# Division at tile 14, projection at tile 15, the queries' third parts made in the first chunk of an image, and the loops over images written out

**Profiler page.** One profiled execution on the slowest core, in us unless ns is written; L12 is line 12 of the kernel. 1 busy time (PEld: TensorE's weight loads), 2 busy tenths in 40 slices (PEclk: granted clock), 3 DMA queues, 4 the chain that ended last, 5 costly groups with the idle time before them and its releaser, 6 DMA issues.

```text
span 1415.2 us, 38266 instructions
## 1 busy us (share of the span) xinstructions
PE 1158.0 (82%) x12441; PEld 788.0 (56%) x12441; DVE 896.2 (63%) x2136; ACT 673.7 (48%) x1867; POOL 579.8 (41%) x1278
## 2 busy tenths in 40 slices
PE   3799999455989788878979897988888888969893
PEld 3455555353656465555656664655556555646561
DVE  2422222696868577667757685867577677858682
ACT  2100000602665566555646565666556565646662
POOL 3000000500637265444545472736365454626371
PEclk8799999655999898878878897988798889989996
DMA  9200000242565466737473655556475737464662
GB/s 254 54 33 32 32 33 34 81 106 41 123 125 147 94 158 132 159 85 164 107 149 98 141 133 107 144 101 166 76 175 125 162 84 161 110 131 116 125 149 60
DMA packets 142490, 159.51 MB, mean 113 GB/s; under 512 B 29952, under 2 KB 119888, under 8 KB 142040
## 3 DMA queue, kind: packets, MB, share of 16 engines
q1 hardware_dynamic: 141432, 153.13, 47.0%
q0 software_dynamic: 864, 3.90, 0.9%
HBM read 86.09 MB, written 70.47 MB: 111 GB/s over the span
## 4 chain that ended last, share of the span: by engine, by line
PE 55%; DMA 18%; DVE 13%; issue 8%; SPq 4%; POOL 1%; ACT 1%; DVEq 0%; POOLq 0%; ACTq 0%
PE PS L1088 14%; PE PS L1194 10%; PE PS L1157 9%; DMA area<-mcol 8%; DMA sums<-packed 7%; PE PS L1178 5%; PE PS L1100 5%; PE PS L1204 4%; PE PS L1171 4%; DVE bias L941 3%; DVE area L983 3%; PE PS L1141 3%; DVE S L1004 2%; SPq L488 2%; DMA area<-x 2%
## 5 line engine op out<-in xcount | busy, mean ns | idle before, releaser
L578 POOL TENSOR_TENSOR halves<-masked 128x96 f32<-128x96 f32 (+1 forms) x512 | 202.7, 396 | 493.4 <-DVE masked L1015 492.9
L1157 PE MATMUL PS<-area 97*128 97x48 bf16 (+1 forms) x4112 | 257.8, 211 | 67.4 <-issue 37.3
L1004 DVE TENSOR_TENSOR S<-PS,bias 128x384 f32<-128x384 f32 (+1 forms) x513 | 283.4, 553 | 43.6 <-PE PS L1157 27.5
L761 ACT ACTIVATE S<-S 128x384 f32<-128x384 f32 (+1 forms) x512 | 269.1, 536 | 81.8 <-DVE S L1004 43.2
L1194 PE MATMUL PS<-S,VT 128*36 128x96 f32 (+1 forms) x4096 | 299.9, 273 | 9.9 <-ACT S L761 9.9
L754 ACT ACTIVATE VT<-PS 128x128 f32<-128x128 f32 x449 | 125.6, 280 | 359.2 <-PE PS L1141 356.1
L1157 PEld LDWEIGHTS PS<-area 97*128 97x128 bf16 x4112 | 186.6, 105 | 160.2 <-issue 91.0
L1194 PEld LDWEIGHTS PS<-S,VT 128*36 128x36 f32 x4096 | 180.9, 121 | 160.7 <-issue 92.0
L1015 DVE TENSOR_TENSOR masked<-PS,cst 128x192 f32<-128x192 f32 (+1 forms) x512 | 181.5, 355 | 102.3 <-PE PS L1194 95.9
L994 DVE TENSOR_REDUCE mcol<-PS 128x6 bf16<-128x480 f32 (+2 forms) x297 | 181.3, 611 | 98.7 <-PE PS L1178 98.7
L1088 PE MATMUL PS<-area 128*128 128x392 f32 x576 | 191.6, 495 | 3.9 <-DVE area L883 3.9
(11 more groups left out here) (87 smaller groups left out, 1141.7 us busy)
## 6 DMA issues: line engine op xcount, KB each, us to landing
k_parts<-area SPq DMA_DIRECT2D x204, 168.0 KB, 3.0
area<-k_parts SPq DMA_DIRECT2D x33, 1008.0 KB, 7.8
q_parts<-area SPq DMA_DIRECT2D x204, 98.0 KB, 2.2
area<-q_parts SPq DMA_DIRECT2D x66, 294.0 KB, 7.6
xa<-x_mid SPq DMA_DIRECT2D x18, 392.0 KB, 4.9
late<-x_mid SPq DMA_DIRECT2D x17, 392.0 KB, 6.9
out<-area SPq DMA_DIRECT2D x17, 392.0 KB, 5.9
den<-sums SPq DMA_DIRECT2D x66, 98.0 KB
```

Of the source, the lines that this page charges most:

```text
L578: nc.gpsimd.tensor_tensor(h, m[:, :, 0:2, :], m[:, :, 2:4, :], ALU.add).then_inc(s["half"], 1)
L761: nc.scalar.activation(S[:, n % 4, 0:cols], S[:, n % 4, 0:cols], ACT.Exp).then_inc(s["probs"], 1)
L1004: nc.vector.tensor_tensor(S[:, n % 4, 0:cols], PS[:, SCORE + n % 2, 0:cols], bias[:, at:at + cols], ALU.add).then_inc(s["biased"], 1)
L1157: last = mm(PS[:, SCORE + n % 2, cols * g:cols * (g + 1)], key_rows[a][0:PEAK_ROW + 1, g, key:key + 128], query_rows[a][0:PEAK_ROW + 1, g, ...
```

**Old kernel.**

- median of 3 runs: 1418.45 us (1417.29 to 1420.87)
- the profiled execution's own time: 1416.97 us
- its span: 1415.2 us
- busy: PE, DVE, ACT, POOL: 1158.0, 896.2, 673.7, 579.8 us
- instructions in the trace: 38266
- mean granted clock of TensorE: 0.849
- DMA queue of the data: 153.13 MB, 47.0% of 16 engines
- DMA queues of the instructions: 1.80 MB and 0.69 MB

**Computes.**

```python
# x: (16, 28, 28, 128) float32
x = x + grouped_conv3x3(group_norm(x), W)          # 32 groups of 4 channels
x = x + neighbourhood_attention(group_norm(x))     # 16 heads of 8, window 7x7
# attention: qkv = x @ w_qkv + b_qkv; for each query the 49 keys of the 7x7 window
# clipped to the image: softmax(q.k / sqrt(8) + rpb[head, dh, dw]) @ v, then @ w_proj + b_proj
```

**Patch.** The division moves from tile 12 to tile 14. The projection's two matmuls, which stood at tiles 13 and 14, both stand at tile 15. The second part of the queries is copied at step 11 in place of 14, and their third part is made at steps 14 and 15 in place of 17 and 18 (a step counts the tiles of an image's two chunks from 0 to 31). In the odd chunk SyncE's program stores the queries' third part before it collects the denominators, and fills the next query rows before it spreads the reciprocals. Every hardware loop over images becomes a loop of Python, so that its body stands in the program once for each iteration, and every wait compares with a constant.

```diff
@@ -320,9 +320,9 @@
         def wait(eng, name, k, j=None, each=None):
-            k += CREDIT.get(name, 0)
-            assert k >= 0 if j is None else k > 0, (name, k)
-            eng.wait_ge(s[name], k if j is None else j * (each or EACH[name]) + k)
+            k += CREDIT.get(name, 0) + (0 if j is None else j * (each or EACH[name]))
+            assert k >= 0, (name, k)
+            eng.wait_ge(s[name], k)
         ident, group = cst[:, C_ID:C_ID + 128], cst[:, C_GROUP:C_GROUP + 128]
...
@@ -340,7 +340,7 @@
         PROJECTED = {0: (KEY, 0), 1: (KEY, 1), 3: (Q, 0), 5: (Q, 1), 26: (VAL, 0), 28: (VAL, 1)}
-        MISC_PROJECT, MISC_TURN = 13, 24
+        MISC_PROJECT, MISC_TURN = 15, 24
         SPREAD_FROM = 10
...
@@ -352,12 +352,12 @@
             return [h for n, heads in split[1 - a if late else a].items() for h in heads if (n < SPREAD_FROM) == late]
-        FIRST_BANK, RECIPROCAL, NORMALIZE, NEXT_IMAGE, RESIDUAL = 1, 6, 12, 30, 20
+        FIRST_BANK, RECIPROCAL, NORMALIZE, NEXT_IMAGE, RESIDUAL = 1, 6, 14, 30, 20
         K_PIECE, Q_PIECE = CHUNK_KEYS // 2, CHUNK_Q
         LEAD = {3: ("k", 0), 5: ("k", 1), 7: ("q", 0)}
-        SECOND = {8: ("k", 0), 10: ("k", 1), 14: ("q", 0)}
+        SECOND = {8: ("k", 0), 10: ("k", 1), 11: ("q", 0)}
         REST = {4: ("k", 0), 5: ("k", 1), 6: ("k", 2), 7: ("k", 3), 8: ("q", 0), 9: ("q", 1)}
-        THIRD = {10: ("k", 0), 11: ("k", 1), 12: ("k", 2), 13: ("k", 3), 17: ("q", 0), 18: ("q", 1)}
+        THIRD = {10: ("k", 0), 11: ("k", 1), 12: ("k", 2), 13: ("k", 3), 14: ("q", 0), 15: ("q", 1)}
         def misc_project(c):
...
@@ -507,16 +507,16 @@
             wait(sp, "scores", 1)
-            with nc.sync.Fori(0, IMAGES // 2) as j:
+            for j in range(IMAGES // 2):
                 for c in range(4):
                     i = c // 2
                     if c % 2:
                         store_keys(j, i + 1, True)
+                        store_queries(j, i + 1, True)
                         collect_denominators(j, c)
-                        store_queries(j, i + 1, True)
                         fill_keys(j, c + 1)
+                        fill_queries(j, c + 1)
                         spread_reciprocals(j, c)
-                        fill_queries(j, c + 1)
                         move_maxima(j, c + 1, False)
...
@@ -810,7 +810,7 @@
                         step = n + TILES * (c % 2)
-                        if n == MISC_PROJECT + 2:
+                        if n == MISC_PROJECT:
                             keep_projection(j, c)
...
@@ -1225,7 +1225,7 @@
             score_tile(None, 0, 1)
-            with nc.tensor.Fori(0, IMAGES // 2) as j:
+            for j in range(IMAGES // 2):
                 for c in range(4):
...
@@ -1234,8 +1234,9 @@
                             patch_scores(j, c + 1, n - FIRST_BANK)
-                        if MISC_PROJECT <= n < MISC_PROJECT + 2:
-                            project_out(j, c, n - MISC_PROJECT)
+                        if n == MISC_PROJECT:
+                            for g in range(2):
+                                project_out(j, c, g)
                         step = n + TILES * (c % 2)
```

More of the change, by code:

```diff
@@ L400, in _ @@
             sp.dma_start(bproj[:, :], b_proj.rearrange("(p o) -> p o", o=1)).then_inc(s["loaded"], 16)
-            with nc.sync.Fori(0, IMAGES // X_RING - 1) as j:
+            for j in range(IMAGES // X_RING - 1):
                 for b in range(X_RING):
@@ L625, in _ @@
             pool.wait_ge(s["init"], INITS)
-            with nc.gpsimd.Fori(0, IMAGES // 2) as j:
+            for j in range(IMAGES // 2):
                 for c in range(4):
@@ L645, in _ @@
             nc.scalar.activation(scratch[:, 0:1], scratch[:, 0:1], ACT.Copy).then_inc(s["warm"], 1)
-            with nc.scalar.Fori(0, IMAGES // X_RING) as j:
+            for j in range(IMAGES // X_RING):
                 for b in range(X_RING):
@@ L804, in _ @@
             spread_too(None, 1, spread_for(SPREAD_TOO, 1, False))
-            with nc.scalar.Fori(0, IMAGES // 2) as j:
+            for j in range(IMAGES // 2):
                 for c in range(4):
@@ L846, in _ @@
             nc.vector.tensor_copy(identb[:, :], ident).then_inc(s["init"], 1)
-            with nc.vector.Fori(0, IMAGES // 2) as j:
+            for j in range(IMAGES // 2):
                 for b in range(2):
@@ L1061, in _ @@
             pe.wait_ge(s["const_in"], 16)
-            with nc.tensor.Fori(0, IMAGES // X_RING) as j:
+            for j in range(IMAGES // X_RING):
                 for b in range(X_RING):
```

**Predicted.** TensorE was taken to run almost without a gap in attention, except at chunk ends (SyncE's queue) and the loop's back edge. 1418 - 37 - 6 - 32 - 8 = 1335 us, range 1300 to 1365 us.

**After the run.** Faster: a run takes 3.4% less time than it did.

The changed kernel takes 1371.5 us (median of 3 runs, 1365.4 to 1371.95) against 1418.45 us: a ratio of 0.9658, 95% interval 0.9619 to 0.9696, that is 47 us less. The profiled execution took 1371.95 us, with a span of 1370.1 us.

What follows compares the result with a forecast made beforehand.

Steps and rivals of the forecast that it cites:

- The back edges of the attention's loop: Attention loop's back edge: 7 gaps where TensorE waits only for instructions; writing the loop out removes them whole, 37 us.
- the clock: TensorE's clock: if it stays up because its gaps close, the time falls below 1310 us.
- The convolution's edges: Convolution loop: the same instruction gap at its back edge, 5.6 us, taken off as 6 us.
- The odd chunk: End of odd chunk: query fill leaves the broadcasts-to-maxima stretch, 3.3 us; less the projection's 1.3, 2 us an image, 32 us.
- The projection's half behind the maxima: After odd chunk: projection's first half runs after the scores waiting for the maxima, not in idle time; costs about 1.3 us.
- The even chunk: Division wait in even chunks: tile 14 brings more spreads ahead of the division than tile 12; 0.5 us an image, 8 us.
- The rival, instruction fetch that cannot keep up with straight code: All 32 chunks: each stalls 3 us for instructions, other terms nothing, 1471 us; slower by over 0.3% given 0.05.

**Why the prediction missed: the loops' sum came out right, the moves' was 40 us too large.**

Forecast were 1335 us, in a range of 1300 to 1365 us: 43 us from the written-out loops and 40 us from the moves of work. Measured were 1371.5 us. The main cause of the 47 us is the loops: written out alone they brought the kernel from 1417.9 to 1373.4 us, 44.5 us, and all the moves on top of that changed nothing outside the noise (ratios to the kernel before of 0.9687, 0.9658 to 0.9716, without them, and 0.9658, 0.9619 to 0.9696, with them). With the hardware loops kept, the same moves made the kernel 15 us slower, so counted in that order the loops gave 61 us and the moves took 15 us of it. In neither order did the moves bring anything.

**The back edges of the attention's loop, forecast 37 us: right in kind, a little small.** Each edge stopped TensorE for 4.93 to 5.80 us with nothing to wait for but instructions, 37.3 us in all, and an image with an edge took 6.26 us longer than one without, 44 us for seven. The edge stops the other engines too, ScalarE for 5.29 us at the same place, and in each of the seven gaps the queues of the instructions move 32 KB, beginning 2.0 to 2.9 us after its start. Of the 6.26 us, 5.4 us are idle time of TensorE, and its matmuls take 0.9 us longer: from an image's first scores to its even reciprocal the mean granted clock was 0.72 with an edge and 0.85 without, and around the edge at 999 us it stood at 1.2 GHz, the lower of its two levels, from 989.8 to 1010.3 us. The forecast named the clock only as a way to less than 1310 us; over the whole kernel its mean went from 0.849 to 0.859.

The Trainium skill, page "Runtime: NRT & Kernel Launch", section "Instruction fetch mechanics", says that a taken branch to a target outside the fetched window forces a fetch and a stall, while straight code is streamed. By that rule the trace agrees on both sides, with those gaps before, and none among the large waits of the kernel with the loops alone.

**The convolution's edges, forecast 6 us: nothing came, and there was nothing.** The 5.6 us read as a gap for instructions belong to the weight loads and not to the matmuls, and 4.0 us of them are the wait for VectorE under another name: in the changed kernel the same gap is put down to VectorE with 3.9 us, and the other 1.6 us are there still. The matmuls' own wait is 3.9 us before and 3.8 us after, and the attention's first scores start at 344.4 us, not 344.6. So it is luck that the loops' 43 us come so near to the measured 44.5 us: one term was too small by about what the other had in excess.

**The odd chunk, forecast 2 us an image, 32 us: this step failed, in size and in mechanism.** It read the query fill as a load that could be taken out of the stretch between broadcasts and maxima. The stretch from the maxima's issue to the next scores did shrink by 2.0 us (5.08 against 7.09 us). But the fill now stands ahead of the reciprocals, which every later step of that chain waits for, and with it put back behind them the kernel took 1367.1 us: the order of the fill is worth nothing, as the reciprocals then came back in 4.3 us and not 7.9 (means of 16). What was really won, by the same run, is about 2.2 us an image from reciprocal to issue (7.65 against 9.84 us), which goes together with a key fill issued 3.2 us ahead of the reciprocals and not 1.0 us, and the query fill ahead of the reciprocals spends it again. The projection's half behind the maxima goes with a segment from those scores to the next reciprocal that is 1.0 us longer (17.93 to 18.93 us); 1.3 had been counted. So 1 us an image is left of the forecast 2.

The Trainium skill, page "DMA: Bandwidth & Descriptors", section "Queues, rings and completion order", says that on each DMA engine descriptors are consumed in ring order. The trace agrees: the same 24.5 KB of reciprocals took 4.3 us in the mean with the query fill behind them and 7.9 us with it ahead, and 9.1 us where both fills went out closer ahead of them.

**The even chunk, forecast 0.5 us an image won: 1 us an image was lost, and this is the larger miss.** The forecast took off the wait for the division and put nothing in its place. The wait did go, all but the one at the program's end, but the stretch between an image's two reciprocals grew from 27.43 us with the loops alone to 28.42 us. It was 28.4 to 28.8 us in each kernel with the late division and projection, and 27.7 and 28.2 us in the two with both at their old tiles. In that stretch of the changed kernel TensorE waits 2.72 us for ScalarE, 53.4 us in all with the short waits: ScalarE copies the queries' second part at step 11 in place of 14, and stands still there until GpSimd has its first part's remainder ready. The prediction never looked at this. But the wait needs both moves: the long one is gone with the copy back at step 14, and also with division and projection back, and in the first case the wait for the division returns and the stretch stays at 28.50 us. That kernel took 1361.4 us, 10 us less than the whole change, and gained them in other stretches; why is open.

By these stretches the moves' account closes: 1 us an image won in the odd chunk and 1 us lost in the even one, where 2 and 0.5 us of gain had been counted.

**The moves as independent terms: they aren't.** With division and projection back at their old tiles and all else as changed, the kernel took 1396.0 us, 24.5 us more. With the second part back as well it took 1408.6 us. So, starting from the loops alone at 1373.4 us: the earlier third parts with SyncE's new order +35 us, division and projection later -47 us, the second part earlier +10 us, together -2 us. These differences are between medians of two sessions on the chip, whose kernels before differ by 3 us. The forecast counted the division's move for next to nothing. It is worth much, but only because of the other move: with the new order the broadcasts are in so late that an early division stood waiting for them for 7.0 and 7.7 us in these two kernels. The second part's price even changes its sign: at step 11 it cost 10 us with the late division and gained 12.6 us with the early one.

**The rival, instruction fetch that cannot keep up with straight code: fell.** With the loops alone an image took 62.28 us, no more than an image of before without a back edge, 62.47 us.

Left open: with the hardware loops kept, the same moves made the kernel 15 us slower (1432.7 against 1417.9 us), and with the loops written out they cost nothing. An image without an edge is 0.55 us longer there, and an edge costs 6.7 us in place of 6.3; its gap is 6.2 us in the mean, against 5.3 us. Why is not shown.

**What to carry to other kernels.**

Where a chain through one DMA queue sets the pace, price a reordering over the whole chain: here a large fill that was moved away from one small urgent transfer was paid for by the small one that it then preceded. Moves that feed one chain are to be costed as a set, not as a sum: here one and the same copy cost or gained 10 us by where another move had been put. A wait that vanishes is worth nothing until the stretch that held it is shorter, so measure the stretch and not the wait. Gaps that the trace puts down to nothing were of two kinds here: those that stood once in each iteration, on several engines at once, were the loop's back edge, and writing the loop out took them away whole; those that ended with the landing of a DMA were a wait that the trace had not named.

**What the hardware showed that was not expected.**

The back edge costs more than its gap: 6.26 us an image against 4.93 to 5.80 us of standing still, the rest being matmuls at the lower granted clock. Writing out the loops did not raise the traffic of instructions: 1.64 and 0.51 MB after, 1.80 and 0.69 MB before, for 33536 and 38266 instructions in the trace. And the time of one and the same 24.5 KB transfer varied from 3.7 to 9.9 us over the odd chunks of all kernels, with the fills that had been issued ahead of it.
